# Decoder layer with 16 experts: expert outputs scattered by token during the expert loop, and a sixth shared chunk ahead of it

## The chip, the cores and the metric

The kernel runs on one core of a Trainium2 chip. The metric is the device time of one execution in microseconds, taken outside of the profiler over several runs. The core has five engines with queues of their own: PE (matmuls, with its weight loads PEld), DVE, ACT, POOL and SP (which here only issues DMAs). They are ordered against each other by semaphores alone.

## What is computed

Three residual layers over X, 4096 tokens (4 x 1024) of width 256, float32:

```
x = x + linear_attention(layernorm(x))            # 16 heads, 64 random features
x = x + cross_attention(layernorm(x), ctx)        # 77 context rows a batch
n = layernorm(x)
shared = (silu(n @ Wg.T) * (n @ Wu.T)) @ Wd.T * sigmoid(n @ g.T)     # inner width 704
p = softmax(n @ gate.T); the two largest of 16 experts, weights scaled to sum 1
expert_out = sum over the 2 chosen e: w_e * (silu(n @ G_e) * (n @ U_e)) @ D_e    # inner width 128
x = x + expert_out + shared
```

## The kernel before, in words

**Layout.** X stays in SBUF as 32 tiles of 128 tokens (T = 32), handled in 8 chunks of 4 tiles (CH = 8, TPC = 4). Two passes over the chunks make the attention; the second also makes the third norm, its transposed copy XT, and the router's logits. The norm of each chunk (XN3C) is also saved by DMA in XN3T, one row of 256 floats per token and tile (line 374).

**Shared layer.** For each chunk u, six pieces f of the inner width (NF = 6): PE makes gate and up (`gate_up`, `gate_up_s`), ACT the silu (line 656), DVE the product (`hid` line 1462, `hid_s` line 1491), and PE multiplies by the down matrix (`down`, `down_s`). After the sixth piece `shared_out(u)` (line 1469) adds the chunk to X on DVE, scaled by SIG. From chunk 3 on (CS = 3) operands are split into a high and a low half and each product is three fast matmuls; DVE then also makes the low halves of the hidden piece (line 1495) and of the next chunk's input (`split_x`, line 1479). CB = 5: chunks 0 to 4 come before the experts, 5, 6 and 7 after them.

**Routing.** DVE works out the two choices, their weights RW, the running counts and a slot for each (token, choice) in a list sorted by expert and padded to full tiles of 128 rows (lines 1529 to 1589), in stages between the pieces of chunk 1; `tile_experts` then gives the expert of each of the ST = 80 tiles. PK1 is the code (16 minus the index) of a token's first expert. POOL scatters the normed rows by slot: 64 indirect DMAs of 128 rows (line 509) from XN3T into `slots_x` in DRAM, which SP had zeroed with ten DMAs of 1 MB (line 365). SP loads the expert weights into ARENA meanwhile.

**Expert loop.** 80 tiles; all engines follow the same order. SP loads 128 rows of `slots_x` into one of four XE buffers once PE has transposed the tile four before (line 392). PE transposes tile s (`tx`, line 1195), makes gate and up of tile s-1 (`gu`) and the down product of tile s-2 (`dn`). ACT copies the transposed rows (718), makes the silu (723) and copies the output to one of four YE buffers (728). DVE copies the gate and up weights of tile s (`copy_w`, line 1646, 128x512) and makes the product of tile s-1 (`hidden`, line 1651). SP stores YE to `slots_y`, in slot order (line 396). The first 8 tiles are written out; the rest is a loop of 9 passes of 8 tiles, and PE and DVE read expert offsets into registers at the start of a pass.

**After the experts.** POOL gathers by slot from `slots_y`: 64 indirect DMAs of 128 rows (line 519) into 16 YG buffers, two for a tile of tokens. DVE's `combine(t)` (line 1674) adds the two rows of tile t, each times its weight: two instructions. The order is written out by hand: after piece f of chunk u, `pair` tiles are combined, the first between the product and its low half, the others behind the low half; two tiles for a piece, with a start three tiles late:

```
pair = max(0, min(T, 2 * (NF * (u - CB) + f) - 3) - tiles)
hid_s(u, f, (lambda t=first: combine(t)) if pair else (lambda: None))
```

What is left after chunk 7's last piece comes ahead of `shared_out(7)`. SP stores a chunk of the output when its combines and its shared part are done (line 409).

## Time and profile before

| | us |
|---|---|
| median of 3 runs (lowest to highest) | 754.4 (753.4 to 754.8) |
| the profiled execution, device time | 751.52 |
| its span, first to last instruction | 749.7 |
| PE busy | 674.1 (90%) |
| DVE busy | 392.2 (52%) |
| ACT busy | 295.1 (39%) |
| POOL busy | 230.6 (31%) |

Busy shares are averages over stages that differ. In the rows, a time is counted from the first instruction; "L752 PE" is a helper's line, through which all matmuls but transposes go, so PE's stages are told by the tile names: SPLIT as an input is the shared layer with split operands, `pT<-IDENT,XN` is an expert tile's transpose, `pK<-XN` its gate and up, `pO<-ARENA,XN` its down product. XN is the program's name of the large buffer XN3, in which XE, YE, WE and YG lie; WQO holds the silu. A busy time of PE is the modelled end of a pipelined instruction, so neighbours overlap a little.

### The profile page before, as it was taken

To read this page: it belongs to the slowest core of one execution; us is meant where nothing else is said; L and a number is where in the kernel's file an instruction comes from. 1 tells how busy PE (TensorE), PEld (TensorE's weight loads), DVE (VectorE), ACT (ScalarE), POOL (GpSimd) and SP (SyncE) were. 2 spreads that over 40 slices of the span, in tenths; PEclk is the share of its full clock that TensorE was granted. 3 is DMA by queue.
4 is the path that set the end of the run, shared out by engine and by line. 5 is a ranking of instruction groups with operands and counts; after the bars stand their busy time and mean duration, and the time that the engine had idled before them with its cause. 6 is when DMAs were issued, how large, how long until landed. Compare 5 with 4: busy or idle time off the path is not lost.

```text
span 749.7 us, 16247 instructions
## 1 busy us (share of the span) xinstructions
PE 674.1 (90%) x5918; PEld 530.3 (71%) x5919; DVE 392.2 (52%) x920; ACT 295.1 (39%) x625; POOL 230.6 (31%) x245
## 2 busy tenths in 40 slices
PE   4899999986799999997799999992999999999792
PEld 2688888853366676775566557882988888888682
DVE  3565555333577776663326773451333434367664
ACT  1144444364555455422133211330555555533120
POOL 3012214000014444313330067775000000067774
PEclk9999999996999999998999999996999999999896
DMA  8942111100001110011110059223454555434453
GB/s 253 352 168 82 57 56 56 56 4 1 1 1 58 57 57 29 30 56 57 57 43 15 0 182 330 99 99 114 133 168 154 165 157 161 140 96 155 145 159 126
DMA packets 49949, 77.34 MB, mean 103 GB/s; under 512 B 8368, under 2 KB 38896, under 8 KB 48624
## 3 DMA queue, kind: packets, MB, share of 16 engines
q1 hardware_dynamic: 42784, 59.61, 22.9%
q0 software_dynamic: 6144, 16.79, 7.1%
q8 instruction: 30, 0.49, 0.3%
q10 hardware_dynamic: 976, 0.33, 0.2%
q14 instruction: 15, 0.12, 0.1%
HBM read 34.76 MB, written 33.55 MB: 91 GB/s over the span
## 4 chain that ended last, share of the span: by engine, by line
PE 67%; POOL 14%; DVE 7%; issue 6%; DMA 4%; ACT 2%; SPq 0%; DVEq 0%; POOLq 0%; ACTq 0%
PE pO L752 20%; PE pK L752 17%; PE pF L752 14%; PE pT L752 10%; POOL slots_x L509 9%; POOL XN L519 3%; PE pT L1195 3%; DMA XN<-slots_y,SLOT 2%; PE pT L940 2%; POOL ARENA L482 2%; PE pT L772 1%; DMA ARENA<-in_xwvT 1%; DVE ln_st L1246 1%; DVE X L1674 1%; ACT ARENA L588 1%
## 5 line engine op out<-in xcount | busy, mean ns | idle before, releaser
L519 POOL DMA_INDIRECT XN<-slots_y,SLOT x64 | 65.2, 1019 | 158.9 <-DMA slots_y<-XN 139.7
L752 PE MATMUL pK<-XN 128*128 128x128 f32 x640 | 86.6, 279 | 0.0
L752 PE MATMUL pO<-SPLIT 128*128 128x256 f32 (+2 forms) x456 | 76.1, 316 | 11.0 <-DVE SPLIT L1495 9.2
L509 POOL DMA_INDIRECT slots_x<-XN,SLOT x64 | 65.4, 1022 | 63.5 <-DVE SLOT L1589 44.3
L431 POOL TENSOR_SCALAR ln_ve<-ln_mv 128x4 f32<-128x4 f32 x24 | 5.5, 231 | 257.8 <-DVE ln_mv L1250 256.5
L752 PEld LDWEIGHTS pK<-XN 128*128 128x128 f32 x640 | 79.3, 195 | 0.4
L752 PEld LDWEIGHTS pO<-SPLIT 128*128 128x128 f32 (+1 forms) x456 | 66.1, 197 | 18.5 <-DVE SPLIT L1495 10.6
L752 PE MATMUL pT<-SPLIT 128*128 128x256 f32 (+1 forms) x480 | 75.4, 310 | 0.0
L752 PEld LDWEIGHTS pT<-SPLIT 128*128 128x128 f32 x480 | 65.9, 193 | 11.0 <-issue 6.1
L1651 DVE TENSOR_TENSOR XN<-XN,pK 128x128 f32<-128x128 f32 x80 | 23.0, 288 | 72.7 <-ACT XN L723 67.2
L656 ACT ACTIVATE WQO<-pK 128x512 f32<-128x512 f32 (+1 forms) x48 | 28.3, 595 | 61.0 <-PE pK L752 60.9
L752 PE MATMUL pK<-SPLIT 128*128 128x512 f32 (+1 forms) x180 | 48.5, 406 | 0.7 <-DVE WQO L1491 0.7
L697 ACT CAST SPLIT<-WQO 128x512 fp32r<-128x512 f32 (+1 forms) x30 | 18.6, 620 | 75.5 <-DVE WQO L1491 75.5
L752 PE MATMUL pO<-ARENA,XN 128*128 x160 | 47.9, 381 | 0.3 <-DVE XN L1651 0.3
L1195 PE MATMUL pT<-IDENT,XN 128*128 128x128 f32 x160 | 31.9, 282 | 17.0 <-DMA XN<-slots_x 13.1
L1646 DVE COPY XN<-ARENA 128x512 f32 x80 | 33.6, 421 | 20.2 <-issue 20.2
L1195 PEld LDWEIGHTS pT<-IDENT,XN 128*128 128x128 f32 x160 | 22.0, 144 | 28.0 <-DMA XN<-slots_x 13.8
L1674 DVE SCALAR_TENSOR_TENSOR X<-XN,RW,X 128x256 f32<-128x256 f32 x64 | 31.1, 485 | 20.1 <-DMA XN<-slots_y,SLOT 17.3
L482 POOL TENSOR_SCALAR ARENA<-X,ln_mv,ln_rstd 128x256 f32<-128x256 f32 x32 | 39.4, 1242 | 1.9 <-POOL ln_rstd L433 1.9
L718 ACT COPY XN<-pT 128x256 f32<-128x256 f32 x80 | 30.2, 377 | 21.9 <-PE pT L1195 21.8
L752 PEld LDWEIGHTS pK<-SPLIT 128*128 128x128 f32 x180 | 33.1, 193 | 7.7 <-issue 1.5
L752 PE MATMUL pF<-SPLIT 128*128 128x512 f32 (+1 forms) x150 | 38.3, 390 | 0.0
(215 smaller groups left out, 1353.3 us busy)
## 6 DMA issues: line engine op xcount, KB each, us to landing
slots_x<-ARENA SPq DMA_DIRECT2D x10, 1024.0 KB, 4.7
XN<-slots_x SPq DMA_DIRECT2D x80, 128.0 KB, 2.1
slots_y<-XN SPq DMA_DIRECT2D x80, 128.0 KB, 1.9
X<-in_x SPq DMA_DIRECT2D x8, 512.0 KB, 5.9
XN<-ARENA SPq DMA_DIRECT2D x8, 512.0 KB, 2.9
XT<-ARENA SPq DMA_DIRECT2D x8, 512.0 KB, 3.1
ARENA<-in_wgu SPq DMA_DIRECT2D x2, 2048.0 KB, 14.2
out<-X SPq DMA_DIRECT2D x8, 512.0 KB, 3.3
```

What stands on the lines that cost most here:

```text
L482: pool.tensor_scalar(XN3C[:, j, :], X[:, bass.ds(TPC * e + j, 1), :].rearrange("p j d -> p (j d)"), mv[:, j, 0:1], rs[:, j:j + 1], ALU.sub ...
L509: pool.indirect_dma_start(slots_x, bass.IndirectOffsetOnAxis(ap=SLOT[:, j, t:t + 1], axis=0), XN3T[:, t, :], None).then_inc(sc, 16)
L519: pool.indirect_dma_start(YG[:, k, :], None, slots_y, bass.IndirectOffsetOnAxis(ap=SLOT[:, j, t:t + 1], axis=0)).then_inc(yg_in[k], 16)
L656: act.activation(SIL[f % 2][P - SF[f]:P, :], pK[f % 2][0:SF[f], :], ACT.Silu).then_inc(silu_rdy, 1)
L697: act.copy(r32(HTH[f % 3][0:SF[f], :]), SIL[f % 2][0:SF[f], :]).then_inc(h_hi, 1)
L718: act.copy(XET[:, k % 2, :], pT[k % 2][:, 0:D]).then_inc(e_tev, 1)
L752: return pe.matmul(out_, lhsT, rhs, start=start, stop=stop, **kw)
L940: last = pe.transpose(pT[h][:, j * P:j * P + P], src[:, j, h * P:h * P + P], IDENT[:, :])
L1195: last = pe.transpose(pT[k % 2][:, h * P:h * P + P], XE[:, k % 4, h * P:h * P + P], IDENT[:, :])
L1646: dve.tensor_copy(WE[:, k % 2, :], ARENA[:, bass.ds(w, KD * 2 * FF)]).then_inc(e_w, 1)
L1651: dve.tensor_tensor(HE[:, k % 2, :], ESIL[:, k % 2, :], pK[k % 2][:, FF:2 * FF], ALU.mult).then_inc(e_h, 1)
L1674: dve.scalar_tensor_tensor(X[:, t, :], YG[:, k, :], RW[:, j, t:t + 1], X[:, t, :], ALU.mult, ALU.add).then_inc(comb if j else comb1, 1)
```

## The change

- `slots_x` rows grow from 256 to 258 floats (XW). The two extra ones carry the token's row number in a new list `rows_y` (from a new constant YROW) and the code of its first expert (PK1); both are put into XN3T by two DVE copies in `weights`.
- In the expert loop DVE works out, for each tile, the destination row of each of its 128 slots (`dest`, two instructions on one column): row number plus 1 where the tile's expert is the token's first choice, and a dump row where the slot is empty. ECODE (two more steps in `tile_experts`) holds the code of each tile's expert.
- POOL scatters each output tile to `rows_y` as soon as it is there, 80 indirect DMAs of 128 rows; the stores in slot order and the 64 gathers are gone.
- After the last scatter has landed SP loads `rows_y` with 8 direct DMAs, one for each chunk of tokens, 8 KB in a row for a partition, into 8 YG buffers that now take XN3 and the weights' place in ARENA.
- CB = 6: chunk 5 moves ahead of the expert loop. The combines go three to a piece, with the same late start counted from chunk 6.
- `slots_x` is zeroed with 12 smaller DMAs instead of 10, four of them at the start.

Each hunk is cut to its changed lines and a line around them.

```diff
--- before.py
+++ after.py
@@ -30,7 +30,9 @@
 assert 2 * SF[-1] == P
-CB = 5
+XW = D + 2
+NZ = 12
+CB = 6
@@ -44,7 +46,7 @@
 NPREP = 2
-NLATE = 4
+NLATE = 5
@@ -60,9 +62,9 @@
                   xwq, xbq, xwkT, xbk, xwvT, xbv, xwoT, xbo,
-                  gwT, wgu, wdn, sgT, suT, sdT, ident_d, tri_d, normpair_d, desc16_d, iota_d, out):
-    slots_x = nc.dram_tensor("slots_x", (ST * P, D), F32, kind="Internal").ap()
-    slots_y = nc.dram_tensor("slots_y", (ST * P, D), F32, kind="Internal").ap()
+                  gwT, wgu, wdn, sgT, suT, sdT, ident_d, tri_d, normpair_d, desc16_d, iota_d, yrow_d, out):
+    slots_x = nc.dram_tensor("slots_x", (ST * P, XW), F32, kind="Internal").ap()
+    rows_y = nc.dram_tensor("rows_y", (4 * P + 2 * T * P, D), F32, kind="Internal").ap()
@@ -76,7 +78,7 @@
         X = sb("X", [P, T, D])
-        XN3 = sb("XN3", [P, T * D])
+        XN3 = sb("XN3", [P, T * XW])
         GW = sb("GW", [P, KD, E + 1])
@@ -96,7 +98,11 @@
         EID = sb("EID", [P, ST], I32)
-        SMALL = sb("SMALL", [P, 12, T])
+        ECODE = sb("ECODE", [P, ST])
+        YROW = sb("YROW", [P, T + 4])
+        DESTF = sb("DESTF", [P, 8])
+        DEST = sb("DEST", [P, 8], I32)
+        SMALL = sb("SMALL", [P, 9, T])
         DESC = sb("DESC", [P, E])
@@ -219,13 +225,13 @@
-        XE = XN3[:, 0:1024].rearrange("p (b d) -> p b d", b=4)
-        XET = XN3[:, 1024:1536].rearrange("p (b d) -> p b d", b=2)
-        ESIL = XN3[:, 1536:1792].rearrange("p (b d) -> p b d", b=2)
-        HE = XN3[:, 1792:2048].rearrange("p (b d) -> p b d", b=2)
-        YE = XN3[:, 2048:3072].rearrange("p (b d) -> p b d", b=4)
-        WE = XN3[:, 3072:4096].rearrange("p (b n) -> p b n", b=2)
-        YG = XN3[:, 4096:8192].rearrange("p (b d) -> p b d", b=16)
+        XE = XN3[:, 0:4 * XW].rearrange("p (b d) -> p b d", b=4)
+        XET = XN3[:, 1040:1552].rearrange("p (b d) -> p b d", b=2)
+        ESIL = XN3[:, 1552:1808].rearrange("p (b d) -> p b d", b=2)
+        HE = XN3[:, 1808:2064].rearrange("p (b d) -> p b d", b=2)
+        YE = XN3[:, 2064:3088].rearrange("p (b d) -> p b d", b=4)
+        WE = XN3[:, 3088:4112].rearrange("p (b n) -> p b n", b=2)
+        YG = [a[:, 2048 * i:2048 * i + 2048].rearrange("p (t w d) -> p t w d", t=TPC, w=2) for a in (XN3, ARENA) for i in range(4)]
@@ -298,10 +304,10 @@
         xe_in = [sem(f"xe_in{k}") for k in range(4)]
-        e_t, e_tev, e_w, e_gu, e_silu, e_h, e_dn, e_yev = (
-            sem(n) for n in ("e_t", "e_tev", "e_w", "e_gu", "e_silu", "e_h", "e_dn", "e_yev"))
+        e_t, e_tev, e_w, e_gu, e_silu, e_h, e_dn, e_yev, e_row, e_dest = (
+            sem(n) for n in ("e_t", "e_tev", "e_w", "e_gu", "e_silu", "e_h", "e_dn", "e_yev", "e_row", "e_dest"))
         ye_out = [sem(f"ye_out{k}") for k in range(4)]
-        yg_in = [sem(f"yg_in{k}") for k in range(16)]
+        yg_in = [sem(f"yg_in{c}") for c in range(CH)]
         comb1, comb = sem("comb1"), sem("comb")
@@ -351,7 +357,8 @@
             for dst, src in ((BOR[:, :], bo[None, :].to_broadcast((P, D))), (TRI[:, :], tri_d),
-                             (DESC[:, :], desc16_d.to_broadcast((P, E))), (IOTA[:, :], iota_d.to_broadcast((P, ST)))):
+                             (DESC[:, :], desc16_d.to_broadcast((P, E))), (IOTA[:, :], iota_d.to_broadcast((P, ST))),
+                             (YROW[:, :], yrow_d)):
                 sp.dma_start(dst, src).then_inc(ld_late, 16)
@@ -360,18 +367,18 @@
             flat = slots_x.rearrange("(p r) d -> p (r d)", p=P)
-            per = ST * D // 10
+            per = ST * XW // NZ
             def zero(i):
                 sp.dma_start(flat[:, bass.ds(i * per, per)], ZERO[:, 0:per]).then_inc(zeroed, 16)
-            zero(0)
-            zero(1)
+            for i in range(NZ - CH):
+                zero(i)
             with sp.Fori(0, CH) as c:
                 sp.wait_ge(t1_ps, 2 * c + 2)
-                zero(c + 2)
+                zero(c + NZ - CH)
             with sp.Fori(0, CH) as d:
                 sp.wait_ge(ln[2][4], TPC * (d + 1))
-                sp.dma_start(XN3T[:, bass.ds(TPC * d, TPC), :], XN3C).then_inc(xn3_save, 16)
+                sp.dma_start(XN3T[:, bass.ds(TPC * d, TPC), 0:D], XN3C).then_inc(xn3_save, 16)
                 sp.wait_ge(t3_a, 2 * d + 2)
@@ -389,20 +396,19 @@
                 wait(sp, e_t, s - 3)
+                wait(sp, e_dest, s - 3)
                 sp.dma_start(XE[:, k % 4, :], slots_x[bass.ds(s * P, P), :]).then_inc(xe_in[k % 4], 16)
-
-            def store(s, k):
-                sp.wait_ge(e_yev, s + 1)
-                sp.dma_start(slots_y[bass.ds(s * P, P), :], YE[:, k % 4, :]).then_inc(ye_out[k % 4], 16)
             for s in range(8):
                 load(s, s)
             with sp.Fori(1, ST // 8) as g:
                 for k in range(8):
                     load(8 * g + k, k)
-                    store(8 * g + k - 8, k)
-            for s in range(ST - 8, ST):
-                store(s, s)
+            for k in range(4):
+                sp.wait_ge(ye_out[k], 16 * (ST // 4))
+            per_token = rows_y[4 * P:4 * P + 2 * T * P, :].rearrange("(p t w) d -> p t w d", t=T, w=2)
+            for c in range(CH):
+                sp.dma_start(YG[c], per_token[:, TPC * c:TPC * c + TPC, :, :]).then_inc(yg_in[c], 16)
             for c in range(CH):
@@ -502,22 +508,18 @@
             pool.wait_ge(slots_rdy, 1)
-            pool.wait_ge(zeroed, 160)
+            pool.wait_ge(zeroed, 16 * NZ)
             pool.wait_ge(xn3_save, 16 * CH)
             for t in range(T):
                 for j in range(2):
                     pool.indirect_dma_start(slots_x, bass.IndirectOffsetOnAxis(ap=SLOT[:, j, t:t + 1], axis=0),
                                             XN3T[:, t, :], None).then_inc(sc, 16)
-            for k in range(4):
-                pool.wait_ge(ye_out[k], 16 * (ST // 4))
-            for t in range(T):
-                if t >= 8:
-                    pool.wait_ge(comb, t - 7)
-                for j in range(2):
-                    k = 2 * (t % 8) + j
-                    pool.indirect_dma_start(YG[:, k, :], None, slots_y,
-                                            bass.IndirectOffsetOnAxis(ap=SLOT[:, j, t:t + 1], axis=0)).then_inc(yg_in[k], 16)
+            for s in range(ST):
+                pool.wait_ge(e_dest, s + 1)
+                pool.wait_ge(e_yev, s + 1)
+                pool.indirect_dma_start(rows_y, bass.IndirectOffsetOnAxis(ap=DEST[:, s % 8:s % 8 + 1], axis=0),
+                                        YE[:, s % 4, :], None).then_inc(ye_out[s % 4], 16)
@@ -643,7 +645,7 @@
             exp_k(CH - 1, 1)
-            act.wait_ge(zeroed, 160)
+            act.wait_ge(zeroed, 16 * NZ)
             for c in range(CH):
@@ -1552,6 +1554,8 @@
                 step(dve.memset(TMP[3][:, 64:128], 0.0))
+                step(dve.tensor_copy(XN3T[:, :, D], YROW[:, 0:T]))
+                step(dve.tensor_copy(XN3T[:, :, D + 1], PK1))
@@ -1593,6 +1597,8 @@
                 step(dve.tensor_reduce(TMP[0][:, 0:ST], GE, AX_X, ALU.add))
+                step(dve.tensor_scalar(ECODE[:, :], TMP[0][:, 0:ST], float(E - 1), -1.0, ALU.min, ALU.mult))
+                step(dve.tensor_scalar(ECODE[:, :], ECODE[:, :], float(E), None, ALU.add))
@@ -1650,28 +1656,38 @@
+            def dest(s, k, n):
+
+                dve.wait_ge(xe_in[k % 4], 16 * (n + 1))
+                wait(dve, ye_out[k % 4], 16 * (n - 1))
+                dve.scalar_tensor_tensor(DESTF[:, k:k + 1], XE[:, k % 4, D + 1:D + 2], ECODE[:, bass.ds(s, 1)], XE[:, k % 4, D:D + 1],
+                                         ALU.is_equal, ALU.add).then_inc(e_row, 1)
+                dve.wait_ge(e_row, s + 1)
+                dve.tensor_scalar(DEST[:, k:k + 1], DESTF[:, k:k + 1], YROW[:, T + k % 4:T + k % 4 + 1], None, ALU.max).then_inc(e_dest, 1)
+
             dve.wait_ge(ld_exp, 16 * 3)
             dve.wait_ge(sc, 16 * 2 * T)
             w = experts_of(0, 8, mybir.EngineType.DVE)
             for s in range(8):
                 copy_w(s, s, w[s])
+                dest(s, s, s // 4)
                 if s >= 1:
                     hidden(s - 1, s - 1)
             with dve.Fori(1, ST // 8) as g:
                 w = experts_of(8 * g, 8, mybir.EngineType.DVE)
                 for k in range(8):
                     copy_w(8 * g + k, k, w[k])
+                    dest(8 * g + k, k, 2 * g + k // 4)
                     hidden(8 * g + k - 1, k - 1)
             hidden(ST - 1, ST - 1)
             def combine(t):
+                dve.wait_ge(yg_in[t // TPC], 16)
                 for j in range(2):
-                    k = 2 * (t % 8) + j
-                    dve.wait_ge(yg_in[k], 16 * (t // 8 + 1))
                     if j:
                         dve.wait_ge(comb1, t + 1)
-                    dve.scalar_tensor_tensor(X[:, t, :], YG[:, k, :], RW[:, j, t:t + 1], X[:, t, :],
+                    dve.scalar_tensor_tensor(X[:, t, :], YG[t // TPC][:, t % TPC, 1 - j, :], RW[:, j, t:t + 1], X[:, t, :],
                                              ALU.mult, ALU.add).then_inc(comb if j else comb1, 1)
@@ -1680,7 +1696,7 @@
                     first = tiles
-                    pair = max(0, min(T, 2 * (NF * (u - CB) + f) - 3) - tiles)
+                    pair = max(0, min(T, 3 * (NF * (u - CB) + f) - 3) - tiles)
                     hid_s(u, f, (lambda t=first: combine(t)) if pair else (lambda: None))
@@ -1720,6 +1736,7 @@
         "desc16": np.arange(E, 0, -1, dtype=np.float32)[None], "iota": np.arange(ST, dtype=np.float32)[None],
+        "yrow": np.concatenate([4 * P + 2 * np.arange(T * P).reshape(P, T), np.arange(4 * P).reshape(4, P).T], 1).astype(np.float32),
     }
```

## Rows read from the trace of the kernel before

**Rows 1.** The page: busy tenths of PE in 40 slices of 18.7 us.

```profile
PE   4899999986799999997799999992999999999792
```

**Rows 2.** Busy time by stretch: PE, PEld, DVE, ACT, POOL; PEclk, DMA share, GB/s.

```profile
510.00:515.00 5.00, 0.00 (x0) 0.00 (x0) 0.67 (x2) 0.00 (x0) 3.83 (x4) 0.81 0.29 105
550.00:600.00 50.00, 48.73 (x374) 44.62 (x374) 19.73 (x63) 28.95 (x93) 0.00 (x0) 1.00 0.53 163
```

**Rows 3.** PE in order of time: start, us, what, idle before and its releaser.

```profile
504.28 4.69 PE L752 MATMUL pO<-SPLIT 128*128 128x256 f32 x36
522.04 1.51 PE L1195 MATMUL pT<-IDENT,XN 128*128 128x128 f32 x4 [13.07 <-DMA XN<-slots_x]
523.35 1.98 PE L752 MATMUL pK<-XN 128*128 128x128 f32 x8
...
654.60 0.69 PE L752 MATMUL pO<-ARENA,XN 128*128 x2 [0.34 <-DVE XN L1651]
654.94 1.74 PE L752 MATMUL pK<-SPLIT 128*128 128x512 f32 x6
...
657.88 1.52 PE L752 MATMUL pK<-SPLIT 128*128 x6
...
681.81 1.66 PE L752 MATMUL pK<-SPLIT 128*128 x6
```

**Rows 4.** POOL's indirect DMAs by line: durations min/median/max, first and last start.

```profile
L509 POOL DMA_INDIRECT slots_x<-XN,SLOT x64: 956/960/2307, 433.9 to 517.6; - x64
DMA to landing us min/median/max: 2.4/2.4/7.0
...
L519 POOL DMA_INDIRECT XN<-slots_y,SLOT x64: 942/946/1852, 658.3 to 741.8; - x64
```

**Rows 5.** DVE in order of time, the last work of the kernel.

```profile
744.98 1.66 DVE L1469 SCALAR_TENSOR_TENSOR X<-pO,SIG,X 128x256 f32<-128x256 f32 x4
```

**Rows 6.** DVE in order of time, chunk 5 behind the experts.

```profile
663.69 0.69 DVE L1491 TENSOR_TENSOR WQO<-WQO,pF 128x512 f32<-128x512 f32 x1 [0.76 <-ACT WQO L656]
664.29 1.07 DVE L1674 SCALAR_TENSOR_TENSOR X<-XN,RW,X 128x256 f32<-128x256 f32 x2
665.28 0.68 DVE L1495 TENSOR_TENSOR SPLIT<-WQO,SPLIT 128x512 fp32r<-128x512 f32 x1
665.88 1.27 DVE L1479 TENSOR_TENSOR SPLIT<-XT,SPLIT 128x1024 fp32r<-128x1024 f32 x1
```

**Rows 7.** The expert loop in order of time, all engines, one pass of 8 tiles.

```profile
576.87 0.29 DVE L1651 TENSOR_TENSOR XN<-XN,pK 128x128 f32<-128x128 f32 x1 [0.66 <-PE pO L752]
...
581.47 0.37 ACT L728 COPY XN<-pO 128x256 f32<-128x256 f32 x1 [0.16 <-PE pO L752]
581.49 1.06 PE L752 MATMUL pK<-XN 128*128 128x128 f32 x8
581.55 0.42 DVE L1646 COPY XN<-ARENA 128x512 f32 x1
...
582.89 0.29 DVE L1651 TENSOR_TENSOR XN<-XN,pK 128x128 f32<-128x128 f32 x1 [0.92 <-ACT XN L723]
...
588.88 0.43 DVE L1646 COPY XN<-ARENA 128x512 f32 x1 [1.06 <-issue]
...
589.91 0.29 DVE L1651 TENSOR_TENSOR XN<-XN,pK 128x128 f32<-128x128 f32 x1 [0.60 <-PE pO L752]
```

**Rows 8.** DVE in order of time: a small instruction of the routing.

```profile
424.88 0.17 DVE L1572 TENSOR_SCALAR ARENA<-ARENA 128x16 int32<-128x16 int32 x1
```

**Rows 9.** POOL and DVE in order of time, one held scatter.

```profile
496.33 1.97 POOL L509 DMA_INDIRECT slots_x<-XN,SLOT  x1 [0.30 <-issue]
496.25 1.22 DVE L1479 TENSOR_TENSOR SPLIT<-XT,SPLIT 128x1024 fp32r<-128x1024 f32 x1
```

**Rows 10.** The page's DMA issues: KB each, median us from issue to landing.

```profile
slots_x<-ARENA SPq DMA_DIRECT2D x10, 1024.0 KB, 4.7
ARENA<-in_wgu SPq DMA_DIRECT2D x2, 2048.0 KB, 14.2
```

## The prediction

> **What bounds the kernel now.** I read the page's slices first: PE is busy nearly throughout, with a hole in slice 28 and a thin place near the end [rows 1]. So the routing, the second pass and the chunks ahead of the experts are PE's, and anything that is put beside them costs nothing while PE has work. In the hole PE does nothing and POOL still issues scatters [rows 2]: PE ends chunk 4 at 504.28 + 4.69 = 509.0 and starts the first expert tile at 522.0, after 13.1 us of waiting for the first load of `slots_x` [rows 3], which waits for the last of 64 scatters [rows 4]. In the expert loop PE is again busy 97% [rows 2]; one pass of 8 tiles takes 589.91 - 576.87 = 13.04 us, 1.63 us a tile [rows 7]. PE leaves the last expert tile at 654.94, and I call that moment T0 [rows 3]. From there the bound is POOL: 64 gathers from 658.3 to 741.8, one every 1.33 us [rows 4], so two for a tile of tokens take 2.65 us, and 32 tiles take 85 us. PE would need less: a chunk takes it 681.81 - 657.88 = 23.9 us [rows 3]. The last gather is followed by the last combine, `shared_out(7)` at 744.98 for 1.66 us and the store, up to 749.7 [rows 5]: T0 + 94.8.
>
> **The sixth chunk ahead.** Chunk 5 adds 23.9 us to PE's work ahead of the experts: it ends at 532.9 instead of 509.0, and covers the whole of the wait (the scatters are issued by 518.6 and landed by 520 [rows 4]). It is no net work, as it leaves the other end. The experts do not start at once: DVE has `shared_out(5)` to do (1.66 us [rows 5]), then reads offsets into registers (1.06 us, the idle time ahead of the copy of a pass [rows 7]), then copies the first weights (0.42). So the first gate and up come at 532.9 + 1.6 + 1.1 + 0.4 = 536.0 instead of 523.35, a shift of 12.65 us. Before, it ran at the lower clock behind the hole: 1.98 us for 8 matmuls against 1.06 [rows 3, 7], for two tiles or so. The new hole is 2 us with transposes in it; the clock may stay up. I take back 0.5 of the 1.2 us.
>
> **The longer rows, the zeros, the constants.** A scatter is bound by POOL, 0.96 us of issue and 0.30 between [rows 4, 9], and there are as many as before with 1032 bytes a row instead of 1024. Should they become slower, the cover is 12 us before it counts: 0. The zeros are 12 smaller DMAs for the same bytes, all under the first pass; YROW's load is one more DMA on SP's queue ahead of the shared weights, which are used much later: 0. The two copies in `weights` and the two steps for ECODE are about 0.2 us each [rows 8]; PE has pieces of chunk 1 and 2 queued then: 0. If that cover were gone it would be under 1 us. ECODE delays the expert weights' load by 0.4 us, which has 80 us.
>
> **`dest` in the expert loop.** Two instructions on one column; nothing in the trace is so small. The nearest row is 0.17 us [rows 8], and with the semaphore between them and register arithmetic I take 0.6 us for both (below 0.35 I see no reason to go; above, 0.9). They stand between `copy_w(s)` and `hidden(s-1)`. There DVE idles 0.92 us waiting for ACT inside a pass and 0.60 at its head [rows 7]. So inside a pass they are free, and at its head they make `hidden` late by 0 to 0.3 us, 9 times. The wait for XE is for a load issued some four tiles earlier. SP's next load now waits for `dest` too, a tile's fraction later, with three tiles in hand. I take +2 us for the loop, with 0 and +5 as ends.
>
> **The scatters in the loop.** 80 POOL issues of 0.96 + 0.30 = 1.26 us against 1.63 us a tile [rows 4, 7]: hidden, if nothing holds POOL. What holds it is in the trace: the scatter that started at 496.33 took 1.97 us because a DVE instruction with two operands in SBUF ran from 496.25 to about 497.35; it ended 1.0 later than usual [rows 9]. Such stretches of up to 1.35 us make the mean pitch 1.33. In the loop POOL is released by ACT's copy of the output, done at 581.84, and the weights' copy on DVE runs from 581.55 to 581.9 [rows 7]: they just miss each other, and POOL is done by 583.1, when the next copy starts. Held for the whole 0.42 it would come every 1.68 us: 80 x 0.05 = 4 us. I take 0. The Trainium skill speaks against the change here: SBUF — State Buffer, SBUF: two separate sides, says that a float32 copy within SBUF on VectorE locks GpSimd out of the port through which it writes descriptors, until about 115 ns after the copy ends. By an estimate from that page a scatter that meets the copy would be held up to 0.54 us, the loop would go at 1.80 us a tile and take 13 us more; no row shows a POOL issue beside such a copy.
>
> So T0 moves to 654.9 + 12.65 - 0.5 + 2 = 669.1.
>
> **Behind the experts.** The last output is copied at T0 + 0.7, scattered (2.4 us to landing [rows 4]) by about T0 + 3.5, and then SP issues eight loads of 1 MB. One such takes 4.7 us by the zeros and about 7 by the weights' pair, 2 MB in 14.2 with small pieces [rows 10]; the zeros also move 8 KB and are nearest. The first lands at T0 + 8.5. Chunk 6 opens with three pieces without combines; the first combine comes 664.29 - 654.94 = 9.35 us after T0 [rows 3, 6], so it just gets its data. The others are needed every 5.6 us or slower, and land every 3 to 5.
>
> Now DVE binds. Pitches from the starts [rows 6]: product 0.60, low half 0.60, a combined tile 0.99, `split_x` 1.14 to 1.27, `shared_out` 1.6. With three tiles a piece takes 0.6 + 0.6 + 3.0 = 4.2 us; PE needs 23.9 / 6 = 4.0. From the third piece of chunk 6 (T0 + 8.75): 4 products and 4 low halves 4.8, 12 tiles 11.9, `split_x` 1.2, up to T0 + 26.6; PE ends its part at T0 + 26.9; `shared_out(6)` to T0 + 28.5. Chunk 7: 12 halves and products 7.2, 20 tiles 19.8, so T0 + 55.5; `shared_out(7)` to T0 + 57.1; the store as before, 749.7 - 746.6 = 3.1: T0 + 60.2.
>
> **The sum.** The end is 669.1 + 60.2 = 729.3 against 749.7: -20.4 us. Against the profiled execution's own 751.5 that is 731.1; the median of the runs lies 2.9 above it, so I put 754.4 - 20.4 = 734.0.
>
> **Rivals.**
> - *The expert loop gets a new pace.* A scatter is held by the weights' copy (0.42) and by one of `dest`'s instructions (0.17 [rows 8]): 1.68 to 1.85 us a tile against 1.63, so +4 to +17 us, 738 to 751. For it: only 0.37 us of slack a tile, and held issues in the trace [rows 9]. Against it: the phase told above. This is the way of the page named above, by whose lock every copy that meets a scatter would hold it.
> - *The loads are late.* If `rows_y` comes at the weights' 7.1 us for 1 MB, the last is there at T0 + 61, and four combines, `shared_out` and the store follow: T0 + 70, so 744. Against it: runs of 8 KB.
> - *Slower than before.* The scatter in the loop is held twice a tile, at its start and while it writes, and its long forms (1.9 to 2.3 us [rows 4]) become the rule. It decides from 1.63 + 20.4 / 80 = 1.89 us a tile; at 2.0 us the loop costs 29 us more and the kernel takes 763. POOL's output buffers then fill, ACT waits, PE waits. For it: durations like that exist. Against it: 64 scatters beside a busy DVE keep a mean pitch of 1.33.
> - *It does not do what it says.* If the hole ahead of the experts stays (DVE's work of chunk 5 slips) and the loads are late too, little is left: 753.
>
> **Numbers.** Forecast 0.62, new pace 0.17, late loads 0.10, no gain 0.02, slower 0.09. 0.2% (1.5 us) is about what can be told from no change. The range takes the forecast's bounds (clock 0.7, `dest` 2 below and 3 above, DVE's pitches 3 either way) and most of the first two rivals: 728 to 748.
>
> **What would show it.** PE's idle time ahead of the first expert tile under 4 us instead of 13; POOL's 80 scatters at 1.63 us with waits for ACT; T0 near 669; first load landed near T0 + 8.5; chunk 7 with DVE back to back at 4.2 us a piece and the end at T0 + 60. It is wrong if a pass of 8 tiles takes over 13.6 us, if DVE waits for loads in chunk 7, or if PE waits over 5 us at the start of the experts.

## The result, and the profile after

| | before | after |
|---|---|---|
| median of the runs, side by side | 753.9 us (751.98 to 754.8, 4 runs) | 727.54 us (726.17 to 728.25, 4 runs) |
| profiled execution | 751.52 us, span 749.7 | 728.25 us, span 726.5 |
| mean granted clock of that profile | 0.961 | 0.973 |

The ratio is 0.9653, 95% interval 0.9636 to 0.967: 26.4 us less by the medians, 23.2 us less between the two profiled spans. The forecast was 20.4 less and 734.0; the range began at 728, half a microsecond above what came. So the direction and the main mechanism held, the size did not, and the result lies just outside the range.

The page of the changed kernel: PE's slices, the clock that was granted in them, the chain of work that ended last, by engine, and the group of the scatters (busy us, mean ns, idle time ahead of them and what ended most of it). Below it, the same chain in the page of before.

```profile
PE   4899999986799999997979999999999999999994
...
PEclk9999999997799999998989999999999999999997
...
PE 84%; DVE 7%; POOL 2%; issue 2%; ACT 2%; DMA 1%; DVEq 0%; SPq 0%; POOLq 0%; ACTq 0%
...
L521 POOL DMA_INDIRECT rows_y<-XN,DEST x80 | 80.7, 1009 | 71.2 <-DVE DEST L1666 65.0
```

```profile
PE 67%; POOL 14%; DVE 7%; issue 6%; DMA 4%; ACT 2%; SPq 0%; DVEq 0%; POOLq 0%; ACTq 0%
```

The 2 of [rows 1] in slice 28 is gone. From slice 22 on PE and its clock are full in every slice but the last; before, 0.81 was granted in the hole [rows 2]. In the page of before POOL has 14% of the chain that ended last and PE 67%. Now it is 2% and 84%.

PE in order of time, the same places as in [rows 3]: start, duration, what, and in brackets the idle time before and what released it.

```profile
528.84 4.70 PE L754 MATMUL pO<-SPLIT 128*128 128x256 f32 x36
...
535.63 1.16 PE L754 MATMUL pK<-XN 128*128 128x128 f32 x8 [1.50 <-DVE XN L1652]
...
546.58 0.43 PE L1197 MATMUL pT<-IDENT,XN 128*128 128x128 f32 x2 [0.48 <-issue]
...
639.30 0.43 PE L1197 MATMUL pT<-IDENT,XN 128*128 128x128 f32 x2 [0.55 <-issue]
...
667.19 1.73 PE L754 MATMUL pK<-SPLIT 128*128 128x512 f32 x6
...
713.88 1.70 PE L754 MATMUL pO<-SPLIT 128*128 128x256 f32 x12 [1.44 <-DVE SPLIT L1497]
718.07 2.61 PE L754 MATMUL pO<-SPLIT 64*128 64x256 f32 x12 [2.49 <-DVE SPLIT L1497]
```

And the first transpose of a pass in the kernel before, seven passes apart:

```profile
548.83 0.43 PE L1195 MATMUL pT<-IDENT,XN 128*128 128x128 f32 x2 [0.46 <-issue]
...
640.26 0.43 PE L1195 MATMUL pT<-IDENT,XN 128*128 128x128 f32 x2 [0.41 <-issue]
```

Chunk 5 ends at 528.84 + 4.70 = 533.5. The first gate and up come at 535.63, after 1.50 us of waiting for DVE's copy of the weights instead of 13.07 for a load. They take 1.16 us for 8 matmuls; before, 1.98 [rows 3]. Seven passes of eight tiles take 639.30 - 546.58 = 92.72 us, 13.25 a pass; before it was 13.06 by the same rows (640.26 - 548.83 = 91.43), 13.04 in the one pass of [rows 7]. PE leaves the last expert tile at T0 = 667.19.

DVE in order of time behind the experts; a row may hold several instructions (the count stands at its end), so two combined tiles are one row of x4.

```profile
676.56 1.00 DVE L1690 SCALAR_TENSOR_TENSOR X<-XN,RW,X 128x256 f32<-128x256 f32 x2
...
678.08 1.92 DVE L1690 SCALAR_TENSOR_TENSOR X<-XN,RW,X 128x256 f32<-128x256 f32 x4
679.91 1.22 DVE L1481 TENSOR_TENSOR SPLIT<-XT,SPLIT 128x1024 fp32r<-128x1024 f32 x1
...
694.26 1.66 DVE L1471 SCALAR_TENSOR_TENSOR X<-pO,SIG,X 128x256 f32<-128x256 f32 x4 [0.75 <-PE pO L754]
695.84 0.68 DVE L1493 TENSOR_TENSOR WQO<-WQO,pF 128x512 f32<-128x512 f32 x1
...
699.78 0.68 DVE L1493 TENSOR_TENSOR WQO<-WQO,pF 128x512 f32<-128x512 f32 x1
...
717.94 3.74 DVE L1690 SCALAR_TENSOR_TENSOR X<-ARENA,RW,X 128x256 f32<-128x256 f32 x8
721.72 1.66 DVE L1471 SCALAR_TENSOR_TENSOR X<-pO,SIG,X 128x256 f32<-128x256 f32 x4
```

The first combine, at 676.56 = T0 + 9.4, has no wait in brackets. Two tiles take 679.91 - 678.08 = 1.83 us, 0.92 each; [rows 6] had led me to 0.99. From 695.84 on DVE runs back to back, a piece of chunk 7 every 699.78 - 695.84 = 3.94 us, the last four tiles in 3.74. The last `shared_out` starts at T0 + 54.5 without a wait, and the span ends at T0 + 59.3. It is now PE that waits for DVE's low halves: 1.44 and 2.49 us in the PE rows above at 713.88 and 718.07.

The indirect DMAs and the loads of `rows_y` by line: durations min/median/max in ns, first and last start; and for the loads the time from issue to landing.

```profile
L521 POOL DMA_INDIRECT rows_y<-XN,DEST x80: 959/1012/1216, 539.6 to 669.0; - x80
...
L411 SPq DMA_DIRECT2D XN<-rows_y x4: 343/428/586, 671.5 to 672.8; - x4
L411 SPq DMA_DIRECT2D ARENA<-rows_y x4: 442/460/477, 673.4 to 674.9; - x4
DMA to landing us min/median/max: 4.5/12.9/21.4
```

POOL's 64 gathers, 658.3 to 741.8 in [rows 4], are gone. The 80 scatters end with the loop, and none took over 1.22 us. The eight loads are issued from 671.5 to 674.9 and land 4.5 us after issue at the earliest and 21.4 at the latest: the first at 676.0 = T0 + 8.8 (forecast 8.5), the last at 696.3 = T0 + 29. Chunk 7's combines want that one only near 718.

### The profile page after: what moved, and what is told of

Same layout as the page of the kernel before. It is cut to its first block, busy times and chain, and to the rows that moved or that the text cites. A ratio compares the mean times of both kernels' runs of the same rounds, so it can differ in the third digit from the quotient of the medians.

```text
span 726.5 us, 16412 instructions
## 1 busy us (share of the span) xinstructions
PE 669.6 (92%) x5918; PEld 527.0 (73%) x5919; DVE 420.3 (58%) x1084; ACT 295.2 (41%) x625; POOL 245.2 (34%) x261
## 4 chain that ended last, share of the span: by engine, by line
PE 84%; DVE 7%; POOL 2%; issue 2%; ACT 2%; DMA 1%; DVEq 0%; SPq 0%; POOLq 0%; ACTq 0%
PE pO L754 26%; PE pK L754 22%; PE pF L754 19%; PE pT L754 10%; PE pT L1197 3%; PE pT L942 2%; POOL ARENA L488 2%; DVE X L1690 2%; PE pT L774 1%; ACT ARENA L590 1%; DMA ARENA<-in_xwvT 1%; DVE ln_st L1248 1%; DVE ARENA L1365 1%; DVE ARENA L1362 1%; DVE ARENA L1371 1%
## 5 line engine op out<-in xcount | busy, mean ns | idle before, releaser
L521 POOL DMA_INDIRECT rows_y<-XN,DEST x80 | 80.7, 1009 | 71.2 <-DVE DEST L1666 65.0
L754 PE MATMUL pO<-SPLIT 128*128 128x256 f32 (+2 forms) x456 | 74.4, 311 | 5.6 <-DVE SPLIT L1497 3.9
L754 PEld LDWEIGHTS pK<-XN 128*128 128x128 f32 x640 | 77.8, 192 | 2.1 <-DVE XN L1652 1.7
L754 PE MATMUL pK<-SPLIT 128*128 128x512 f32 x180 | 47.2, 397 | 0.0
L754 PE MATMUL pF<-SPLIT 128*128 128x512 f32 x150 | 38.2, 390 | 0.0
L1248 DVE BATCH_NORM_STATS2 ln_st<-X 128x6 f32<-128x256 f32 (+1 forms) x96 | 33.7, 413 | 7.1 <-DMA X<-in_x 4.6
L725 ACT ACTIVATE XN<-pK 128x128 f32<-128x128 f32 x80 | 22.2, 278 | 37.9 <-PE pK L754 37.9
L730 ACT COPY XN<-pO 128x256 f32<-128x256 f32 x80 | 29.8, 373 | 14.6 <-PE pO L754 14.6
```

Of the source, the lines that this page charges most:

```text
L521: pool.indirect_dma_start(rows_y, bass.IndirectOffsetOnAxis(ap=DEST[:, s % 8:s % 8 + 1], axis=0), YE[:, s % 4, :], None).then_inc(ye_out[s ...
L725: act.activation(ESIL[:, k % 2, :], pK[k % 2][:, 0:FF], ACT.Silu).then_inc(e_silu, 1)
L730: act.copy(YE[:, k % 4, :], pO[k % 2][:, 0:D]).then_inc(e_yev, 1)
L754: return pe.matmul(out_, lhsT, rhs, start=start, stop=stop, **kw)
L1248: dve.bn_stats(st[:, j, :], X[:, TPC * c + j, :]).then_inc(ln[n][0], 1)
```

## The experiments

Each row is timed beside the kernel before on the same chip; "span" is that of its profile.

| label | time, us | kernel before beside it | ratio, 95% | span |
|---|---|---|---|---|
| e1_before_again | 751.61 | 751.32 | 1.0003 (0.9992 to 1.0014) | 750.7 |
| e2_token_scatter_cb5 | 737.56 | 751.32 | 0.9808 (0.9794 to 0.9823) | 736.6 |
| e3_sixth_chunk_only | 758.77 | 751.32 | 1.0099 (1.0082 to 1.0115) | 756.9 |
| e4_dest_twice | 727.67 | 751.32 | 0.9672 (0.9656 to 0.9688) | 726.4 |
| e5_extra_copy | 729.72 | 751.32 | 0.9716 (0.9701 to 0.9731) | 727.7 |
| e8_extra_tensor_tensor | 728.71 | 751.32 | 0.9698 (0.9683 to 0.9713) | 727.3 |
| e6_pool_combines_4 | 728.01 | 751.32 | 0.9693 (0.9672 to 0.9714) | 727.4 |
| e7_pool_combines_8 | 729.57 | 751.32 | 0.9713 (0.97 to 0.9726) | 729.2 |
| e9_act_scales | 734.93 | 752.92 | 0.9764 (0.974 to 0.9788) | 732.4 |
| e10_after_again | 727.08 | 752.92 | 0.9665 (0.9641 to 0.9688) | 725.3 |
| e11_act_scales_some | 724.48 | 751.04 | 0.9643 (0.9624 to 0.9662) | 724.7 |

### The two halves of the change

**e1_before_again**: no edit. Is 754.4 where the kernel before stands?

> The kernel before, unchanged, to see how its span and granted clock move from run to run. The profiled execution took 751.5 us where the median was 754.4, and my sum took the whole of that difference along. If the executions differ by how often PE falls to the lower clock behind the experts, the spans should spread over 750 to 753 us with the mean clock falling as the span grows, and the median stay near 754 (ratio 0.998 to 1.002). Rival: the profiled execution is simply another kind, and the timed ones lie together within 0.5 us.

Measured: 751.61 (750.37 to 753.28, 12 runs), and 751.32 (749.88 to 753.28) over the 17 runs beside it. So 754.4 is not where it stands, and a spread of 3 us is not the 0.5 of the rival either. Its profile has the span 750.7 at a mean clock of 0.962, against 749.7 at 0.961, so the clock does not explain the difference between those two. The gathers do: POOL's indirect DMAs by line,

```profile
L519 POOL DMA_INDIRECT XN<-slots_y,SLOT x64: 945/949/2017, 657.8 to 742.6; - x64
```

take 84.8 us from first to last start, 83.5 in [rows 4]. What moves the timed runs between 750 and 755 stays open. The mean clock does not tell: those of these runs that had the lowest, 0.954, took 751.1 to 753.3 us.

**e2_token_scatter_cb5**: the changed kernel with its chunks ahead of the experts set back.

```
-CB = 6
+CB = 5
```

> The changed kernel with the sixth chunk put back behind the experts (CB = 5), the scatter by token kept. Theory (the scatter by token frees the end, the chunk ahead fills the hole): the 13 us hole ahead of the experts is back and PE leaves them near 655. Three chunks follow at DVE's pace for two and PE's for one: 28.5 + 26.5 + 21.5 + 4.7 = 81 us behind that, so a span of 736 and a time near 738, ratio 0.975 to 0.985. Rival (the chunk ahead is what gains, the scatter little): above 745. Rival (the hole costs nothing once the end is free): 728.

Measured: 737.56, that is 13.8 less than the kernel before. PE in order of time:

```profile
521.12 1.20 PE L1197 MATMUL pT<-IDENT,XN 128*128 128x128 f32 x4 [11.88 <-DMA XN<-slots_x]
522.37 2.05 PE L754 MATMUL pK<-XN 128*128 128x128 f32 x8
...
656.59 1.73 PE L754 MATMUL pK<-SPLIT 128*128 128x512 f32 x6
```

The hole is back (11.88 us of waiting for a load of `slots_x`), the first 8 matmuls behind it take 2.05 us, and T0 = 656.59. From there three chunks are left. PE alone needs 3 x 23.9 = 71.7 us for them, and the end comes at 736.6 - 656.59 = 80.0 us behind T0. So the scatter by token alone takes the end from T0 + 94.8 to T0 + 80.0.

**e3_sixth_chunk_only**: the kernel before with

```
-CB = 5
+CB = 6
```

> The kernel before with only the sixth chunk moved ahead (CB = 6), outputs still stored by slot and gathered by POOL. Theory: PE leaves the experts 12 us later, and POOL's 64 gathers take the same 94.8 us behind that to the end, so the span grows by 12 to 762 and the ratio is 1.014 to 1.018, slower. Rival (the hole was a bound of its own): 741, ratio 0.984.

Measured: 758.77, slower by 7.5 us (0.8 to 1.2%). POOL's gathers by line:

```profile
L519 POOL DMA_INDIRECT XN<-slots_y,SLOT x64: 942/946/1328, 668.7 to 748.9; - x64
```

PE leaves the experts at 665.36, 10.4 later, and behind them the 64 gathers are still there: 668.7 to 748.9, one every 1.27 us, T0 + 91.5 at the end. The chunk that left the end took nothing from it, as the end was POOL's. It gave POOL slightly freer going, 80.2 us against 83.5. The span grew by 7.2 us and not by the 12 expected: the first gate and up comes 11.8 us later (535.18), the loop gets 1.4 back, and the end behind T0 3.3. So the two halves are -13.8 and +7.5, and together -24 to -26: the sixth chunk pays only once the gathers are gone, and then it is worth about 10 us (737.56 to 727.5).

### The expert loop: `dest`, and what holds a scatter

**e4_dest_twice**: both instructions of `dest` a second time, on columns of their own, ahead of the real second one.

```
+                dve.scalar_tensor_tensor(DESTG[:, k:k + 1], ...).then_inc(e_row2, 1)
+                dve.wait_ge(e_row2, s + 1)
+                dve.tensor_scalar(DESTH[:, k:k + 1], DESTG[:, k:k + 1], ...)
```

> The changed kernel with the two instructions that find the destination rows made twice (the second pair into buffers that nobody reads, with its own semaphore wait). In the changed kernel DVE still idles 0.54 us a tile behind them. Theory (they are free as long as they fit): another 0.45 us a tile fits, 0 to 3 us more, 727.5 to 731. Rival (they are on the path, and the loop was kept by something else getting cheaper): 0.45 x 80 = 36 us more, 763.

Measured: 727.67, the time of the changed kernel. DVE in order of time, one tile inside a pass, first of the changed kernel and then of this one:

```profile
657.91 0.21 DVE L1663 SCALAR_TENSOR_TENSOR DESTF<-XN,ECODE 128x1 f32<-128x1 f32 x1
658.16 0.21 DVE L1666 TENSOR_SCALAR DEST<-DESTF,YROW 128x1 int32<-128x1 f32 x1
658.91 0.29 DVE L1657 TENSOR_TENSOR XN<-XN,pK 128x128 f32<-128x128 f32 x1 [0.54 <-ACT XN L725]
659.12 0.42 DVE L1652 COPY XN<-ARENA 128x512 f32 x1
```

```profile
609.18 0.21 DVE L1666 SCALAR_TENSOR_TENSOR DESTF<-XN,ECODE 128x1 f32<-128x1 f32 x1
...
610.19 0.29 DVE L1660 TENSOR_TENSOR XN<-XN,pK 128x128 f32<-128x128 f32 x1 [0.29 <-ACT XN L728]
```

An instruction on one column takes 0.21 us, and the pair holds DVE for 0.46 (657.91 to 658.37), where the prediction had 0.6. DVE's wait for ACT shrinks from 0.92 [rows 7] to 0.54 and, with `dest` twice, to 0.29: all of it comes out of time in which DVE waited. Only at the head of a pass, where there is less to take from, something is left; seven passes take 93.11 us here and 92.72 in the changed kernel.

**e5_extra_copy** and **e8_extra_tensor_tensor**: one more DVE instruction behind `dest`, a copy within SBUF or an addition of two operands in SBUF, on columns that nothing else uses then.

```
+                dve.tensor_copy(XN3[:, 5120:6144], XN3[:, 6144:7168])
```

```
+                dve.tensor_tensor(XN3[:, 5120:5632], XN3[:, 6144:6656], XN3[:, 6656:7168], ALU.add)
```

> The changed kernel with one more DVE copy a tile, 128x1024 within SBUF (about 0.68 us, into a place that nobody reads), behind the destination rows, so that it runs where POOL's scatter starts. Rule of the Trainium skill (SBUF: a float32 copy on VectorE locks GpSimd out until it ends): the scatters are held by up to 0.4 us, durations near 1.3 to 1.4 us instead of 0.96 to 1.02. Theory from the changed kernel's trace, where a copy inside a scatter's issue held neither: durations stay near 1.0 us. In both cases the loop slips by at most 0.15 us a tile through DVE itself, so 727 to 740; POOL at 1.7 us a tile would make it 733 or more.

> The same with a DVE instruction of the same length and place that reads two operands in SBUF (128x512, 0.69 us) in place of the copy. In the kernel before, such instructions held the start of a scatter till their end. Theory: here they hold every scatter that starts inside them, durations 1.2 to 1.4 us, and the time stays at that of the extra copy as long as POOL's pitch is under 1.63 us a tile. Rival (holding needs something else, such as a long instruction): durations as in the changed kernel.

Measured: 729.72 and 728.71, some 2.4 and 1.4 us above the changed kernel; the loop of their profiles is longer by 0.7 and 0.8 us (table below), and where the rest comes from stays open. DVE and POOL in order of time, in the first and in the second:

```profile
603.75 0.69 DVE L1667 COPY XN<-XN 128x1024 f32<-128x1024 f32 x1
604.02 1.24 POOL L521 DMA_INDIRECT rows_y<-XN,DEST  x1 [1.06 <-DVE DEST L1666]
```

```profile
603.26 0.68 DVE L1667 TENSOR_TENSOR XN<-XN 128x512 f32<-128x512 f32 x1
603.54 1.24 POOL L521 DMA_INDIRECT rows_y<-XN,DEST  x1 [1.28 <-DVE DEST L1666]
```

And the same two engines in the changed kernel:

```profile
657.10 1.01 POOL L521 DMA_INDIRECT rows_y<-XN,DEST  x1 [0.50 <-DVE DEST L1666]
657.57 0.42 DVE L1652 COPY XN<-ARENA 128x512 f32 x1
...
658.72 0.96 POOL L521 DMA_INDIRECT rows_y<-XN,DEST  x1 [0.61 <-DVE DEST L1666]
```

In the first two the extra instruction is running when the scatter starts: it has 0.42 and 0.40 us in common with it, and the scatter takes 1.24 instead of 0.96. Over all 80 the median goes from 1012 ns to 1192 and 1190: held, against the 1.0 us expected from the changed kernel's trace, but by less than the 1.3 to 1.4 of the other expectation. In the changed kernel the copies of the weights start at 657.57 and at 659.12 (DVE rows above), 0.47 and 0.40 us inside an issue that began at 657.10 and 658.72; those issues take 1.01 and 0.96, and the copies 0.42, as without a scatter. So in these cases what decides is which of the two comes first. The changed kernel has both: once in a pass the copy of the weights is running when a scatter starts.

```profile
573.56 0.43 DVE L1652 COPY XN<-ARENA 128x512 f32 x1 [0.92 <-issue]
573.62 1.20 POOL L521 DMA_INDIRECT rows_y<-XN,DEST  x1 [0.50 <-issue]
```

That is so for 9 of its 80 scatters; 7 of them take 1.19 to 1.22 us. The order is not all of it, though. In the same place of a pass of e5 the copy of the weights is running when the scatter starts, and the extra copy begins 0.48 to 0.67 us into the issue. There the scatter takes 1.28 to 1.47 us, and with e8's addition in place of the extra copy 1.02 to 1.21. Why the copy adds there and the addition does not stays open. A scatter every 1.63 us with 1.24 of issue still fits, and the loop keeps its pace.

### Behind the experts: who binds

If DVE binds there, taking work off it must bring the end nearer, as long as the engine that takes the work over has the time.

**e6_pool_combines_4** and **e7_pool_combines_8**: the first 4 or 8 of the 32 tiles are combined on POOL, two scalings in place and two additions each; the chunk loads are put in an order in which DVE's come first.

```
+            for t in range(TPC * NPC):
+                pool.wait_ge(yg_in[t // TPC], 16)
+                ...
+                    pool.tensor_scalar(y[j], y[j], RW[:, j, t:t + 1], None, ALU.mult).then_inc(pstep, 1)
+                ...
+                pool.tensor_tensor(X[:, t, :], X[:, t, :], y[0], ALU.add).then_inc(pstep, 1)
+                ...
```

> The changed kernel with the combines of 4 of the 32 tiles on POOL, four plain instructions a tile, first in the order of loads. Theory (behind the experts DVE binds, 0.92 us for a combined tile): 3.7 us less, 723 to 725. Rival (DVE is not what binds the end): 727.5. Rival (POOL's instructions hold DVE's, which read two operands in SBUF): 730 or more.

> The same with 8 tiles on POOL, whose 32 instructions at 1.24 us take 40 us of the 59 behind the experts. Theory: DVE's work shrinks by 7.4 us, and PE's own time is reached first (T0 + 48.1, then 1.6 and 3.1): 6 us less, 720.5 to 722. Rival (POOL holds DVE): 730 or more, and worse than with 4 tiles. Rival (POOL too slow): its last tile is late and with it a store, above 727.

Measured: 728.01 and 729.57; no gain from 4, where 3.7 us were expected, and 8 are some 2 us slower instead of 6 faster. All engines in order of time, e7:

```profile
682.13 1.37 DVE L1706 SCALAR_TENSOR_TENSOR X<-XN,RW,X 128x256 f32<-128x256 f32 x2
...
683.42 1.23 DVE L1512 TENSOR_TENSOR SPLIT<-WQO,SPLIT 128x512 fp32r<-128x512 f32 x1
684.09 2.49 POOL L533 TENSOR_SCALAR XN<-XN,RW 128x256 f32<-128x256 f32 x2
```

Beside POOL's arithmetic DVE's combined pair takes 1.37 us instead of 1.00, and a low half 1.23 instead of 0.69. DVE does a quarter of the combines less and each of its instructions is up to nearly twice as long.

**e9_act_scales**: ACT scales the rows of chunks 1 to 7 in place, and DVE adds whole chunks, two instructions of 128x1024 for four tiles instead of eight of 128x256.

```
+                                act.activation(y, y, ACT.Copy, scale=RW[:, 1 - w, TPC * c + t:TPC * c + t + 1]).then_inc(scaled, 1)
...
+                dve.tensor_tensor(xc, xc, YG[c][:, :, 0, :], ALU.add).then_inc(comb1, 1)
```

> The changed kernel with the combines of chunks 1 to 7 parted: ACT multiplies each row by its weight in place (two instructions of about 0.37 us a tile), DVE adds whole chunks, two instructions of 128x1024 (about 1.22 us each, as split_x with the same shape), 0.61 us a tile instead of 0.92. Theory (DVE alone binds the time behind the experts and ACT, unlike POOL, holds nobody): DVE's work falls by some 9 us, PE's own time is reached, the end comes near 53 us after the last expert tile instead of 59.3: 720.5 to 723. Rival (ACT, with 4.2 us a piece, takes over as the bound): 724 to 726. Rival (the end is bound by the loads or by something else): 727.5 as before.

Measured: 734.93, 8 us slower than the changed kernel, and beyond all that was expected. ACT and DVE in order of time:

```profile
680.04 3.30 ACT L714 ACTIVATE XN<-XN,RW 128x256 f32<-128x256 f32 x8
683.25 0.57 ACT L659 ACTIVATE WQO<-pK 128x512 f32<-128x512 f32 x1
...
683.93 0.69 DVE L1500 TENSOR_TENSOR WQO<-WQO,pF 128x512 f32<-128x512 f32 x1 [2.02 <-ACT WQO L659]
...
707.65 0.69 DVE L1500 TENSOR_TENSOR WQO<-WQO,pF 128x512 f32<-128x512 f32 x1 [1.38 <-ACT WQO L659]
```

Eight scalings take ACT 3.30 us in one block, and the activation that DVE's product needs is queued behind them: DVE idles 2.02 us for it. A piece takes 5.14 us (702.51 to 707.65) instead of 3.94. Here DVE waits, and the pace is that of ACT and DVE in turn: silu 0.57, product 0.69, ACT's split of the product 0.62 and the scalings 3.30, one behind the other.

**e11_act_scales_some**: the same with less, and spread: ACT scales two tiles (four instructions) a piece, 18 tiles in all, which DVE adds in pairs; the other 14 are combined as before.

```
+SINGLES = {2: (0, 1, 2), 3: (3,), 4: (6, 7), 5: (10,), 6: (11,), 7: (16,), 8: (17, 20), ...}
+PAIRS_OF = {3: 4, 4: 8, 5: 12, 6: 14, 7: 18, 8: 22, 9: 24, 10: 28, 11: 30}
```

> The changed kernel with 18 of the 32 tiles scaled by ACT, two tiles a piece behind the split of the product (1.65 us), and added by DVE in pairs (two instructions of 128x512, 0.69 us each); 14 tiles stay as they were. With all chunks on ACT its ring of silu, product, split and eight scalings was 5.1 us a piece and bound the end at 735; here that ring is 3.4 us, under PE's 4.0. Theory: DVE's work behind the experts falls by 4 us and the end with it, 723 to 725. Rival (ACT's scalings still delay a silu on the path): 726 to 729. Rival (the pairs hold the low halves back): 728 or more.

Measured: 724.48, the fastest of all; 2.6 to 3.1 us below the changed kernel's medians (727.08 and 727.54). PE, ACT and DVE in order of time:

```profile
535.66 2.07 PE L764 MATMUL pK<-XN 128*128 128x128 f32 x8 [1.50 <-DVE XN L1662]
...
668.44 1.72 PE L764 MATMUL pK<-SPLIT 128*128 128x512 f32 x6
...
695.48 1.66 DVE L1481 SCALAR_TENSOR_TENSOR X<-pO,SIG,X 128x256 f32<-128x256 f32 x4 [1.04 <-PE pO L764]
...
705.38 1.71 ACT L717 ACTIVATE ARENA<-ARENA,RW 128x256 f32<-128x256 f32 x4
...
707.17 0.69 DVE L1712 TENSOR_TENSOR X<-X,ARENA 128x512 f32<-128x512 f32 x1
...
718.12 1.70 PE L764 MATMUL pO<-SPLIT 64*128 64x256 f32 x12 [2.06 <-DVE SPLIT L1507]
```

Four scalings are 1.71 us, short enough not to hold the activation up, and a pair is added in two instructions of 0.69. The end comes at 724.7 - 668.44 = 56.3 us behind T0 instead of 59.3. All of that lies in chunk 7: `shared_out(6)` starts at T0 + 27.0 here and at T0 + 27.1 in the changed kernel, and waits for PE in both. The ratios of e11 and e10 to the kernel before have intervals that overlap; the stretch behind T0 is what tells the two apart.

**e10_after_again**: no edit, the changed kernel.

> The changed kernel, unchanged, on the same chip and beside the same runs of the kernel before. Theory: 727.5 (within 1), with a ratio that shows how much of the first comparison's 0.965 was the kernel before being measured at 753.9: against 751.3 it should be 0.968 to 0.969.

Measured: 727.08 (726.84 to 728.15, 5 runs), 25.8 below the kernel before beside it.

### All profiles cut at the same two moments

The first gate and up, T0, and the end of the span, each read as above:

| | first gate and up | from there to T0 | from T0 to the end |
|---|---|---|---|
| forecast of the change | 536.0 | 133.1 | 60.2 |
| before, again (e1) | 523.35, 522.82 | 131.6, 131.7 | 94.8, 96.2 |
| e2, five chunks ahead | 522.37 | 134.2 | 80.0 |
| e3, no `dest` | 535.18 | 130.2 | 91.5 |
| after, again (e10) | 535.63, 534.55 | 131.6, 131.5 | 59.3, 59.3 |
| e4 | 535.15 | 132.0 | 59.3 |
| e5, e8 | 536.18, 535.67 | 132.3, 132.4 | 59.2, 59.3 |
| e6, e7 | 535.93, 536.41 | 131.3, 131.2 | 60.2, 61.6 |
| e9 | 534.41 | 131.5 | 66.5 |
| e11 | 535.66 | 132.8 | 56.3 |

The middle column splits the loop's cost. e3 has the sixth chunk, its clock and no `dest`: 130.2. With `dest` it is 131.5, so `dest` costs 1.3 to 1.4 us. Before and e3 run the same loop, and what differs is the clock at its start: 1.4 us. (e2 has the low clock and `dest` together, and its 134.2 is 1.3 more than the two apart would make; that stays open.) The last column is as steady as 0.1 us over five profiles that differ only ahead of T0, so 56.3 and 66.5 are no chance.

## Why the prediction was right or wrong

**The sixth chunk ahead: right, 0.4 us over.** Forecast 533 for its end and 536.0 for the first gate and up; 533.5 and 535.63 came. The idle time ahead of the experts is 1.5 us, under the 4 that I had named. That it is no gain by itself, as it only moves work from the other end, is what e3 shows: +7.5 us with the gathers still there.

**The clock: the first term that was off.** I took back 0.5 of 1.2 us. The 8 matmuls behind the short gap took 1.16 us and the next 1.06, against 1.98 and 1.62 before, and the loop's start gave back 1.4 us by e3.

**`dest`: mechanism right, size 0.6 over.** I took 2 us for the loop; 1.3 to 1.4 by the table. Free inside a pass, a fifth of a microsecond at its head: 13.25 against 13.06.

**The scatters: the cost of nothing was right, the reading behind it was not.** They are issued beside the loop at its own pace, and the wait is the one I named, ACT's copy of the output. The profile puts 65.0 of POOL's 71.2 us of idle time down to `dest`, but it names the semaphore that moved last, and `dest` works some three tiles ahead: in the median a scatter starts 4.9 us after its own tile's `dest` and 0.78 us after its own tile's copy. The copy ahead of the scatter that starts at 658.72 (shown with e5):

```profile
657.57 0.37 ACT L730 COPY XN<-pO 128x256 f32<-128x256 f32 x1 [0.23 <-PE pO L754]
```

It ends at 657.94, and 657.94 + 0.78 = 658.72. These 0.78 us are what I left out. I had POOL start with the end of ACT's copy, at 581.84, while the copy of the weights by its row ran to 581.55 + 0.42 = 581.97 and not to 581.9, so by that reading the two met. And I had POOL done when the next copy starts; it is in the middle of the issue, and the next copy begins 0.4 us behind its start and holds nothing. Once in a pass the phase is another and the copy does hold a scatter, for 0.2 us, with time to spare behind it. So that the term was nothing is in part luck.

The rival of a new pace was 1.68 us a tile or more; 1.66 came (13.25 / 8), and that is `dest`, not a hold. e5 and e8 made nearly every scatter meet a running instruction, and even so the loop lost less than a microsecond, as 1.24 + 0.30 is still under 1.63. The rival that ends slower needed 1.89 us a tile and came nowhere near.

A copy or a two-operand instruction that is already running when a scatter starts delays it by 0.28 us, and by 1.01 in [rows 9]. The Trainium skill (SBUF — State Buffer, SBUF: two separate sides) has the shared port pair go to whichever starts first, for its whole instruction, while the other blocks fully. This case's trace agrees where DVE is first. Where POOL is first it does not: the weights' copies that start inside an issue take their usual 0.42 us. Nor does the delay look like a scatter locked out until 115 ns behind the copy: it was 0.12 to 0.14 us less than what the two had in common, here and in [rows 9] (DVE's instruction there ends at 496.25 + 1.22 = 497.47, not at 497.35). How much of an issue is done before it needs the port no run shows, so when it was let in stays open.

**The loads: right.** First landing forecast at T0 + 8.5, came at T0 + 8.8; first combine T0 + 9.35, came at T0 + 9.4 without a wait. The rival of late loads had the last one at T0 + 61; it was T0 + 29.

**Behind the experts: right about the engines, 0.9 us over.** Forecast T0 + 60.2, measured T0 + 59.3. Chunk 6 was done at T0 + 28.65 (28.5 forecast), with 0.75 us in which DVE waited for PE ahead of `shared_out(6)`. Chunk 7 took 25.9 us from there to the last `shared_out` instead of 27.0, as a combined tile is 0.92 us and not the 0.99 of [rows 6]: 20 x 0.07 = 1.4, of which 1.1 is seen. That DVE binds chunk 7 is shown by e11: 18 tiles made cheaper on DVE brought the end 3.0 us nearer, all of it there, while chunk 6 ends with PE, as forecast. e6, e7 and e9 alone would not have shown it.

**The failed step is the sum, in its sizes and its baseline.** Against the profiled span the forecast was 729.3 and 726.5 came: 0.4 from the chunk's shift, 0.9 from the clock, 0.6 from `dest`, 0.9 behind the experts, all four on one side. The other half of the miss is the baseline. I carried the 2.9 us between the profiled execution (751.5) and the median of three runs (754.4) over to the changed kernel. The kernel before stood at 751.3, 752.9 and 751.0 when it was run again, the changed one at 727.5 and 727.1, with its profiled execution at 728.3, above its median. So of the 6.5 us by which 734.0 was too high, 2.8 are the sum's (731.1 against 728.3 for the profiled execution); 2.9 were carried over and 0.7 are the changed kernel's median below its profiled execution (rounded figures). Why single executions of the kernel before lie up to 5 us apart stays open.

## What to carry to other kernels

One half of a change can cost time alone and gain once the other half is there (+7.5 us, and then 10 less): price the later stage as it will be, not as it is, and ask which engine ends it. When an engine binds only by a little, hand over only as much as the other has room for, in pieces shorter than the wait that they would otherwise cause, as ACT's four scalings did here and its eight did not. When a profile names a releaser, ask whether that work was not long done for the tile in question. Set a sum on the profiled execution that it was read from, and take the spread of the median as a term of the range, not of the forecast.

## What the hardware showed that I had not expected

- The gap of 1.50 us ahead of the experts left the clock up in nine of ten profiles with six chunks ahead (1.16 us for the first 8 matmuls), but not in e11's: 2.07 and then 1.54 us, at a granted clock of 0.66 from 535 to 540, and T0 1.2 us later in the loop. The kernels do the same work up to there. So this gain isn't a certain one. Behind 2.49 us of waiting for DVE the changed kernel's last 12 matmuls took 2.61 us (granted clock 0.58 from 718 to 721), and behind 2.06 us e11's took 1.70 (0.81).
- DVE is slowed by POOL's arithmetic on float32 rows in SBUF (1.00 to 1.37 us a pair of combines, 0.69 to 1.23 a low half), while POOL's scatters, about 1.5 us apart, left DVE's copies at 0.42.
- A scatter starts 0.78 us behind the end of the ACT copy that releases it: the median of the 80 in each of the ten profiles with the scatter by token.
- A scatter of 128 rows of 1032 bytes takes POOL 0.96 us, as one of 1024 bytes does.
- Eight loads of 1 MB on SP's queue land 4.5 us after issue for the first and 21.4 for the last of them, so about 2.9 us apart: (696.3 - 676.0) / 7.
